# Edge codes of a graph-attention kernel that serve as matmul operands after transposing

## What was changed

The byte of an edge is now 0xC0 and that of no edge 0; merging is (sign xor 0x40) and edge byte, so an up is 0x80, a down is 0x40 (2.0 in fp8), nothing is 0. 0x80 is minus zero in fp8, so the transposed bytes are multiplied as the downs as they are; the ups are the bytes shifted right by one and masked with 0x40. The copy out of PSUM is declared int32 instead of float32. The transposed units have a ring of four instead of two, in the space of the old `downs`, and the copy waits for the multiplication of the unit four before instead of for the ups and downs of the unit two before. Ups and downs now have the same value, so the scaling of `ab` goes.

```diff
--- before.py
+++ after.py
@@ -25,12 +25,8 @@
 
 
 
-NONE = 0x70
-TAG = 0x42424242
-UP = 0x40404040
-DOWN = 0x30303030
-UP_VALUE = 2.0
-DOWN_VALUE = 0.5
+EDGE = 0xC0
+DOWN = 0x40404040
 
 
 def build_gat(nc, x, adj, W, a, out, s_nodes):
@@ -47,6 +43,7 @@
     UT = UW // TW
     RT = 8
     RM = 4
+    RC = 4
     BU = 8
     PU = BU // 2
     NU = NW * PU
@@ -71,7 +68,7 @@
         adj_ring = sb("adj_ring", [P, RT, TW], I32)
         code = sb("code", [P, RM, UW], U8)
         work = sb("work", [P, 8, UW], U8)
-        ups, downs, codeT, sign = work[:, 0:2], work[:, 2:4], work[:, 4:6], work[:, 6:8]
+        ups, codeT, sign = work[:, 0:2], work[:, 2:6], work[:, 6:8]
         trow = sb("trow", [P, N])
         Wh = sb("Wh", [P, JB, FX])
         V = sb("V", [P, JB, 2 * FP], F16)
@@ -157,7 +154,6 @@
         s_ab = sem("alpha_beta_ready")
         s_umin = sem("umin_ready")
         s_flag = sem("flag_ready")
-        s_abs = sem("alpha_beta_scaled")
         s_Y = sem("Y_ready")
         s_hi = sem("high_parts_ready")
         s_lo = sem("low_parts_ready")
@@ -173,7 +169,7 @@
         s_code = sem("codes_of_a_unit_written")
         s_T = sem("unit_transposed")
         s_codeT = sem("transposed_unit_copied")
-        s_ud = sem("ups_or_downs_written")
+        s_up = sem("ups_written")
         s_mult = sem("unit_multiplied")
         s_acc = [sem(f"sums_of_pair_taken_{i}") for i in range(2)]
         s_low = sem("low_parts_of_sums_copied")
@@ -337,13 +333,13 @@
                                          scale=-1.0).then_inc(s_sign, 1)
 
                 def copy_unit(i, k):
-                    act.wait_ge(s_ud, i * 2 * BU + 2 * k + 2)
+                    act.wait_ge(s_mult, i * BU + k + 1)
                     act.wait_ge(s_T, RM + i * BU + k + 1)
-                    nc.scalar.activation(codeT[:, k % 2].bitcast(F32), unitT[k % 2], ACT.Copy).then_inc(s_codeT, 1)
+                    nc.scalar.copy(codeT[:, k % RC].bitcast(I32), unitT[k % 2].bitcast(I32)).then_inc(s_codeT, 1)
 
                 def copy_lows(i, o):
 
-                    act.wait_ge(s_mult, TWO + (i * 2 + o + 1) * PU)
+                    act.wait_ge(s_mult, RC + (i * 2 + o + 1) * PU)
                     nc.scalar.activation(lows[:, o], acc_pair[o].rearrange("p k (s l f) -> p k s l f", s=2, l=2)[:, :, :, 1],
                                          ACT.Copy, scale=1.0 / SPLIT).then_inc(s_low, 1)
 
@@ -398,7 +394,6 @@
             @block.vector
             def _(dve):
                 dve.sem_inc(s_code, TWO)
-                dve.sem_inc(s_ud, 2 * TWO)
                 dve.sem_inc(s_acc[0], ONE)
 
                 def centre(b):
@@ -435,21 +430,20 @@
                     for c in range(UT):
                         dve.wait_ge(s_adj[t + c], (i * 2 + k // PU) * 16 + 16)
                     nc.vector.tensor_scalar(code[:, k % RM, :], adj_ring[:, t:t + UT, :].rearrange("p t w -> p (t w)"), 0.0,
-                                            float(NONE), ALU.is_le, ALU.mult).then_inc(s_edge, UT)
+                                            float(EDGE), ALU.is_gt, ALU.mult).then_inc(s_edge, UT)
 
                 def codes(i, k):
                     dve.wait_ge(s_edge, (i * BU + k + 1) * UT)
                     dve.wait_ge(s_sign, i * BU + k + 1)
                     mine = code[:, k % RM].bitcast(I32)
-                    nc.vector.scalar_tensor_tensor(out=mine, in0=sign[:, k % 2].bitcast(I32), scalar=TAG, in1=mine,
-                                                   op0=ALU.bitwise_xor, op1=ALU.bitwise_or).then_inc(s_code, 1)
-
-                def ups_and_downs(i, k):
+                    nc.vector.scalar_tensor_tensor(out=mine, in0=sign[:, k % 2].bitcast(I32), scalar=DOWN, in1=mine,
+                                                   op0=ALU.bitwise_xor, op1=ALU.bitwise_and).then_inc(s_code, 1)
+
+                def find_ups(i, k):
                     dve.wait_ge(s_codeT, TWO + i * BU + k + 1)
-                    dve.wait_ge(s_mult, i * BU + k + 1)
-                    for bits, part in ((UP, ups), (DOWN, downs)):
-                        nc.vector.tensor_scalar(part[:, k % 2].bitcast(I32), codeT[:, k % 2].bitcast(I32), bits, bits,
-                                                ALU.bitwise_and, ALU.bitwise_xor).then_inc(s_ud, 1)
+                    dve.wait_ge(s_mult, i * BU + k + RC - 1)
+                    nc.vector.tensor_scalar(ups[:, k % 2].bitcast(I32), codeT[:, k % RC].bitcast(I32), 1, DOWN,
+                                            ALU.logical_shift_right, ALU.bitwise_and).then_inc(s_up, 1)
 
                 def take_sums(i, o):
 
@@ -571,9 +565,6 @@
                 dve.wait_ge(s_total, 1)
                 nc.vector.tensor_reduce(tot[:, 0:F], total_ps.rearrange("p (r f) -> p f r", f=F), AX.X, ALU.add)\
                     .then_inc(s_acc[1], ONE)
-                dve.wait_ge(s_ab, 1)
-
-                nc.vector.tensor_scalar(ab[:, :], ab[:, :], UP_VALUE / DOWN_VALUE, None, ALU.mult).then_inc(s_abs, 1)
                 dve.wait_ge(s_umin, 1)
                 nc.vector.tensor_scalar(flag[:, :], umin[:, :], lim[:, 6:7], LEAST * SPLIT, ALU.mult, ALU.is_lt)\
                     .then_inc(s_flag, 1)
@@ -582,7 +573,7 @@
                     for k in range(BU):
                         if not (last and k + 2 >= BU):
                             codes(i, k + 2)
-                        ups_and_downs(i, k)
+                        find_ups(i, k)
                         if not (last and k + 3 >= BU):
                             edges(i, k + 3)
                         if k == 2 and not first:
@@ -594,7 +585,7 @@
                             take_sums(i, 0)
 
                 dve.wait_ge(s_lo, 2 * NR)
-                dve.wait_ge(s_abs, 1)
+                dve.wait_ge(s_ab, 1)
                 body(0, first=True)
                 with dve.Fori(1, NI - 1) as i:
                     body(i)
@@ -606,7 +597,7 @@
             @block.tensor
             def _(pe):
                 pe.sem_inc(s_T, RM)
-                pe.sem_inc(s_mult, TWO)
+                pe.sem_inc(s_mult, RC)
                 pe.wait_ge(s_w, 48)
                 pe.wait_ge(s_const, 7)
                 nc.tensor.transpose(psum[0:F, 7, 0:P], W2[:, :], ident[:, :]).then_inc(s_wp, 1)
@@ -682,10 +673,10 @@
                     sums_of = acc[o][b]
                     if k % PU == 0:
                         pe.wait_ge(s_acc[o], ONE + i)
-                    pe.wait_ge(s_ud, 2 * TWO + (i * BU + k + 1) * 2)
+                    pe.wait_ge(s_up, i * BU + k + 1)
                     pe.sem_inc(s_go, 1)
-                    up8, down8 = [m[:, k % 2].bitcast(F8).rearrange("p (g q b) -> p g b q", q=P, b=2)
-                                  for m in (ups, downs)]
+                    up8, down8 = [m.bitcast(F8).rearrange("p (g q b) -> p g b q", q=P, b=2)
+                                  for m in (ups[:, k % 2], codeT[:, k % RC])]
                     for j in range(HB):
                         jb = h * HB + j
                         nc.tensor.matmul(sums_of[:, 0:FP], up8[:, j // 2, j % 2], V[:, jb, 0:FP],
```

## The computation

```python
h = jnp.maximum(_layernorm(x, axis=-1), 0.0)
Wh = h @ W
a1, a2 = (a[:F_OUT, 0], a[F_OUT:, 0])
e = (Wh @ a1)[:, None] + (Wh @ a2)[None, :]
e = jax.nn.leaky_relu(e, negative_slope=0.2)
scores = jnp.where(adj > 0, e, NEG_INF)
attention = jax.nn.softmax(scores, axis=1)
x = x + jax.nn.elu(attention @ Wh)
```

## Baseline

| | |
|---|---|
| time, median of 3 runs | 743.15 us (742.93 to 743.79) |
| the profiled execution | 743.62 us, span 741.7 us |
| VectorE (DVE) busy | 694.1 us, 94% |
| TensorE (PE) busy | 655.4 us, 88% |
| ScalarE (ACT) busy | 636.4 us, 86% |
| DMA | 275.02 MB, mean 371 GB/s |
| chain that ended last | DVE 64%, issue 17%, PE 9%, ACT 4% |

### One profiled run, no edit

One profiled execution on the slowest core, in us unless ns is written; L12 is line 12 of the kernel. 1 busy time (PEld: TensorE's weight loads), 2 busy tenths in 40 slices (PEclk: granted clock), 3 DMA queues, 4 the chain that ended last, 5 costly groups with the idle time before them and its releaser, 6 DMA issues.

```text
span 741.7 us, 24886 instructions
## 1 busy us (share of the span) xinstructions
PE 655.4 (88%) x10422; PEld 638.1 (86%) x10422; DVE 694.1 (94%) x769; ACT 636.4 (86%) x361; POOL 55.4 (7%) x47
## 2 busy tenths in 40 slices
PE   5853998989999898989999898989899898989891
PEld 5643998989999898989899898989899898989891
DVE  7797999999999999999999999999999999999961
ACT  5587998989989898989989898989899898989830
POOL 1000000200101010100001010102001010101000
PEclk9975999999999999999999999999999999999996
DMA  9663999999999999999999999999999999999600
GB/s 319 257 261 123 396 421 419 408 420 405 421 399 421 414 406 421 401 421 402 420 398 421 409 412 419 399 422 402 420 398 422 403 416 414 406 421 402 270 17 8
DMA packets 42882, 275.02 MB, mean 371 GB/s; under 512 B 4976, under 2 KB 9072, under 8 KB 10096
## 3 DMA queue, kind: packets, MB, share of 16 engines
q1 hardware_dynamic: 41024, 270.55, 89.9%
q0 software_dynamic: 1536, 4.20, 1.5%
q10 hardware_dynamic: 304, 0.03, 0.0%
HBM read 272.66 MB, written 2.10 MB: 370 GB/s over the span
## 4 chain that ended last, share of the span: by engine, by line
DVE 64%; issue 17%; PE 9%; ACT 4%; DVEq 3%; DMA 1%; POOL 0%; ACTq 0%
DVE code L437 34%; DVE work L451 20%; PE psum L693 4%; PE psum L691 3%; ACT work L335 2%; PE psum L676 1%; DVE code L444 1%; DVE parts L458 1%; DVEq L436 1%; DVE sums L463 1%; DVE fill L470 1%; DVE sums L474 1%; ACT trow L309 1%; PE psum L632 1%; DVE V L537 1%
## 5 line engine op out<-in xcount | busy, mean ns | idle before, releaser
L691 PE MATMUL psum<-V,work 128*128 128x130 f16 x4096 | 505.0, 222 | 6.1 <-DVE work L451 5.8
L693 PE MATMUL psum<-V,work 128*128 128x130 f16 x4096 | 505.2, 224 | 0.0
L335 ACT ACTIVATE work<-trow,ns 128x4096 int8<-128x4096 f32 x128 | 474.7, 3708 | 0.0
L691 PEld LDWEIGHTS psum<-V,work 128*128 128x128 fp8e4 x4096 | 407.7, 100 | 11.7 <-issue 10.5
L693 PEld LDWEIGHTS psum<-V,work 128*128 128x128 fp8e4 x4096 | 404.0, 99 | 0.0
L437 DVE TENSOR_SCALAR code<-adj_ring 128x4096 uint8<-128x4096 int32 x128 | 292.5, 2285 | 0.0
L676 PE MATMUL psum<-identb,code 128*128 128x128 bf16 x2048 | 140.1, 223 | 53.3 <-DVE code L444 45.2
L342 ACT ACTIVATE work<-psum 128x1024 f32<-128x1024 f32 x128 | 131.1, 1024 | 56.8 <-DVE work L451 29.5
L676 PEld LDWEIGHTS psum<-identb,code 128*128 128x128 bf16 x2048 | 122.6, 100 | 59.1 <-DVE code L444 47.6
L451 DVE TENSOR_SCALAR work<-work 128x1024 int32<-128x1024 int32 x256 | 164.8, 686 | 2.7 <-PE psum L693 2.7
L444 DVE SCALAR_TENSOR_TENSOR code<-work,code 128x1024 int32<-128x1024 int32 x128 | 156.6, 1224 | 7.5 <-ACT work L335 4.8
(11 more groups left out here) (78 smaller groups left out, 134.1 us busy)
## 6 DMA issues: line engine op xcount, KB each, us to landing
adj_ring<-in_adj SPq DMA_DIRECT2D x256, 1024.0 KB, 8.3
work<-in_x SPq DMA_DIRECT2D x4, 512.0 KB, 6.1
xg<-in_x POOLq DMA_DIRECT2D x16, 128.0 KB, 7.7
out_y<-res POOLq DMA_DIRECT2D x16, 128.0 KB, 6.4
W<-in_L_gnn_W ACTq DMA_DIRECT2D x2, 16.0 KB, 4.4
a_sb<-in_L_gnn_a ACTq DMA_DIRECT2D x1, 0.5 KB, 4.9
```

Of the source, the lines that this page charges most:

```text
L335: nc.scalar.activation(sign[:, k % 2].bitcast(I8), trow[:, h * UW:(h + 1) * UW], ACT.Sign, bias=ns[:, B:B + 1] if isinstance(B, int) else ...
L691: nc.tensor.matmul(sums_of[:, 0:FP], up8[:, j // 2, j % 2], V[:, jb, 0:FP], start=h == 0 and j == 0, stop=False, skip_group_check=True)
L693: last = nc.tensor.matmul(sums_of[:, FP:2 * FP], down8[:, j // 2, j % 2], V[:, jb, FP:2 * FP], start=False, stop=h == 1 and j == HB - 1, s ...
```

## On the chip

Faster: a run takes 2.4% less time than it did.

The kernel after took 724.55 us (median of 4 runs, 723.94 to 726.44), the kernel before 743.04 us (4 runs, 740.74 to 743.79). The ratio is 0.9762, 95% interval 0.9739 to 0.9785: 18.5 us less by the medians. The profiled execution has a span of 720.2 us, against 741.7 us.

A forecast was written before the change was run, and what follows sets the result against it. VectorE was taken to bound the kernel at 5.17 us per unit, then the transfers at 5.06; 0.11 to 0.15 us saved times 128 units gives 14 to 19 us: 726 us predicted, range 707 to 740.

The forecast's parts named there:

- VectorE sets the pace before: Kernel before, stretch read: VectorE sets the pace of 5.17 us per unit, busy 196.07 of 200 us.
- The pass left costs what one did before: VectorE's remaining pass, a shift and a mask, should cost the same 0.685 us as each pass before.
- VectorE falls from 5.07 to 4.38 us per unit: VectorE's busy time per unit: removing one 0.685 us pass takes it from 5.07 to about 4.38 us.
- The transfers are the next floor, at 420 GB/s or 5.06 us per unit: Loads of adj plus shares of x and result: 2.12 MB per unit at a 420 GB/s ceiling, 5.06 us, highest floor.
- the forecast 0.11 to 0.15: Saving per unit, in us, expected to show out of 0.69 us saved on VectorE.
- the forecast 14 to 19: Total saving in us: 0.11 to 0.15 us per unit times 128 units.
- The deeper ring only takes idle time of engines that are not the floor: Deeper ring and combined wait shorten no engine's work, only take some idle time of ScalarE and TensorE; no size given.
- TensorE's 4.83 us is the floor behind the transfers, about 703 us: Side case: if transfers have room above 423 GB/s, TensorE's 4.83 us per unit is the floor, time near 703 us.
- it had been put at 4.8: ScalarE per unit: sign 3.709 and copy 1.025 us, 4.73, with small work 4.8 us.
- The integer copy may be slower: Copy out of PSUM on ScalarE: if 1.5 us instead of 1.025, ScalarE needs 5.3 us per unit, about 757 us.

## Review

### Why the prediction was right, and where it was not

The main cause, as measured: the change takes one of VectorE's two short passes per unit off an engine that set the pace, and the gain ends where the transfers of `adj` become the slowest. With an equal pass added to the new kernel alone it took 741.06 us instead of 724.55. With a quarter of the bytes left out the new kernel took 687.06 us, the old one, at 743.33, was unchanged. The ring of four transposed units is needed for it: with a ring of two the new kernel took 805.53 us.

**VectorE sets the pace before: right.** It was busy 98% of the time, and fewer bytes did not help it.

**The pass left costs what one did before: right**, 686 ns against 685. The Trainium skill, "VectorE: DVE Perf Modes", section "Mode 2×_2P — use both read ports for one tensor", says that the mode that gives two results per cycle by reading one tensor through both ports is there only for instructions with a single source tensor. The trace agrees: the pass with one source took 686 ns for 1024 int32 and the merge with two 1223 ns.

**VectorE falls from 5.07 to 4.38 us per unit: the term was too large.** It fell to 4.55, by 0.53 us, and with an equal pass added to the new kernel it rose by 0.54. In the trace of before the two passes together kept the engine busy 149.3 us over 116 units, 1.29 us, though each shows 0.685: instructions in a row overlap. The second one so cost 0.60 us at most. In the new kernel VectorE also stops 60 times for a tile; I think this loses some overlap of its neighbours, since the figure was 4.47 us with fewer bytes, but no run isolates it. It did not matter to the time, as the floor lay above.

**The transfers are the next floor, at 420 GB/s or 5.06 us per unit: right, and the total in part by luck.** Measured were 421 GB/s and, from 206 us on, 5.06 us. The best slices of before stood at 421 to 423 GB/s again and again, and with nearly twice the time from issue to landing (15.5 us against 8.2) no slice rose above 424, so more waiting requests do not lift the rate. Against 5.18 us before that is 0.12 us per unit, near the lower end of the forecast 0.11 to 0.15, and 15 us over 128 units. The measured 18.5 us, the upper end of the forecast 14 to 19, holds a term that the sum lacked: in the profiled execution 16 early units, from 90 to 166 us, took 4.72 us each on tiles that already lay in the ring, and gained 7.0 us where 0.12 us each would have given 2. The Trainium skill, "DMA: Bandwidth & Descriptors", section "Measured (HBM→SBUF, 128 partitions, SWDGE, issued from GpSimd)", has 425 GB/s for a core loading 16 MB by itself; the 421 here, from another queue, agree.

**The deeper ring only takes idle time of engines that are not the floor: wrong.** It was judged as an extra beside the removed pass and given no term. With the ring back at two and all else new the kernel took 805.53 us, 81 us above the new one and 8.5% slower than the old. The copy waits for the end of a multiplication instead of an early VectorE pass, 83.4 us of idle time in 96 units, and the loop of copy, sign, merge, transpose and multiply turned in 5.5 to 5.6 us per unit. The time came out right because the change carried both parts. I should have followed who reads the copied unit last, before and after.

**TensorE's 4.83 us is the floor behind the transfers, about 703 us: wrong.** By its own terms the sum is 0.34 us over 128 units, which gives 700 us. With a quarter fewer bytes ScalarE was the floor, at 4.69 us per unit and 687.06 us; it had been put at 4.8. TensorE needed 4.65 (198.47 of 200 us), close behind. Its 4.83 held work at a lower clock: the granted clock was 0.97 in the stretch that it came from and 1.00 here, which is about 0.15 of the 0.18 us, an estimate from 3% of 5.17 us. This was the side case and not in the forecast's sum.

**The integer copy may be slower:** it was not, 1018 ns against 1025.

### What to carry to other kernels

A pass taken from the engine that sets the pace is worth only the distance to the next floor, and no more than the busy time that it adds, here 0.54 us of a duration of 0.69. Read a floor of the transfers from the best slices of their rate. A full ring lets the first units run faster than that floor, so take the time per unit from starts in a late stretch and count the early one by itself. When an intermediate buffer goes and the next engine reads its source directly, the source is held until that engine is done: count the slots from the new last reader, as too few cost 81 us here and the pass saved 18. A DMA share of 100% does not say that the transfers bind: look at who waits for them, and at how even the slices are.

### What the runs showed of the hardware

TensorE's clock fell after some of its long gaps and not after others, and where it fell the same work took longer. The windows rows of the kernel before around two gaps (busy us and instructions of PE, PEld, DVE, ACT, POOL; granted clock, DMA share, GB/s):

```profile
286.00:288.00 2.00, 0.28 (x5) 0.10 (x2) 1.90 (x5) 1.17 (x1) 0.00 (x0) 1.00 1.00 418
288.00:290.00 2.00, 1.44 (x23) 1.30 (x24) 2.00 (x4) 0.40 (x1) 0.00 (x0) 1.00 1.02 426
290.00:292.00 2.00, 2.00 (x38) 2.00 (x36) 1.97 (x2) 2.00 (x2) 0.00 (x0) 1.00 0.99 414
292.00:294.00 2.00, 2.00 (x39) 2.00 (x37) 2.00 (x3) 2.00 (x1) 0.00 (x0) 1.00 1.02 418
...
408.00:410.00 2.00, 2.00 (x38) 2.00 (x36) 1.68 (x5) 2.00 (x1) 0.00 (x0) 1.00 0.99 414
410.00:412.00 2.00, 0.58 (x10) 0.40 (x7) 1.90 (x5) 1.46 (x1) 0.00 (x0) 1.00 1.04 434
412.00:414.00 2.00, 1.15 (x18) 1.01 (x19) 2.00 (x4) 0.11 (x1) 0.00 (x0) 0.98 0.97 406
414.00:416.00 2.00, 2.00 (x20) 2.00 (x20) 1.98 (x1) 2.00 (x2) 0.00 (x0) 0.50 1.02 426
416.00:418.00 2.00, 2.00 (x27) 2.00 (x25) 1.99 (x3) 2.00 (x1) 0.00 (x0) 0.66 1.04 418
418.00:420.00 2.00, 2.00 (x38) 2.00 (x36) 2.00 (x2) 1.23 (x3) 0.00 (x0) 1.00 1.00 414
```

The engine idled 2.3 us between 410 and 414 us; after that the granted clock was 0.50, the lower of its two levels (1.2 instead of 2.4 GHz), and 20 instead of 38 matmuls passed in 2 us, all shown as busy. It also idled 2.3 us between 286 and 290 us, and there the clock stayed at 1.00. Of 14 such gaps from 100 to 700 us, each with 2.0 to 2.3 us of idle time, eight were followed by the lower clock and six were not; what sets them apart no run here shows. With the ring of two, where 82 waits of at most 1.7 us came, the clock stayed at 1.00 in spite of 15% idle time, and so it did in the new kernel with a quarter of the bytes left out, where TensorE was busy 99% of the time.

Taking a quarter of the bytes away left VectorE's comparison at 2287 ns in both kernels (2285 in the old and 2299 in the new one with all bytes): the transfers' writes slow its reads by 12 ns, 0.5%, at most here.
